# Draining the first pass of an external-attention block: who computes the last tiles' parts

## The chip, the cores and the metric

One core of a Trainium2 chip. The metric is the device time of one execution in microseconds, and lower is better. The engines are TensorE (PE in the profile, its weight loads PEld), VectorE (DVE), ScalarE (ACT), GpSimd (POOL) and SyncE (SP), which issues all DMAs of this kernel. All data are fp32.

## What is computed

```python
# x: (16, 64, 64, 512), C = 512 channels, K = 128 memory slots
h = group_norm(x, groups=32)                 # per sample, no affine part
q = einsum('bhwc,dc->bhwd', h, Wq) + bq
attn = einsum('bnc,kc->bnk', q, Mk)          # 4096 tokens a sample
attn = softmax(attn, axis=tokens)
attn = attn / (1e-9 + attn.sum(axis=slots))
o = einsum('bnk,ck->bnc', attn, Mv) + bv
o = batch_norm(o) * gamma + beta             # mean and variance over all samples
y = x + leaky_relu(o + h, 0.2)
```

The batch statistics of `o` need no pass over `o`: its mean follows from the sum of `attn` over all tokens, and its variance from `attn`'s Gram matrix (K x K, the sum of attn^T attn over all tokens). Both are complete only when the last token is through the first pass.

## The kernel before, in words

The 65,536 tokens are cut into 128 tiles of 512 tokens, 8 tiles to a sample ("batch" in the code). The first pass computes `attn` tile by tile, writes it to DRAM and accumulates its sum and its Gram matrix. The second pass reads x and `attn` again and computes y. Between the two lies a chain of small operations that makes the batch norm's factors.

The first pass is a software pipeline written out by hand: each engine has one loop `for s in range(STEPS)` (150 steps), and in step s it does each stage of the work for the tile `s - LAG` of that stage (`tile_at`, L259). Each engine's queue runs strictly in the order of its own loop; semaphores tie the engines together. Per tile:

- TensorE transposes x into PSUM (L468, step s = tile), ScalarE copies it to the `ring` (L698), VectorE takes the statistics (L915).
- Lag 9: of the last quarter of the channels, ScalarE makes `x_hl`'s hi part (L739, fp32r) and GpSimd the lo part, x - hi (L392), the last entry of GpSimd's step. Lag 10: TensorE computes the logits, three plain fp32 matmuls of 512 columns (L499) and three fp32r matmuls for the last quarter (L506), which wait for the lo part. VectorE takes the row maximum (L922). Lag 11: ScalarE takes the exponential (L685).
- Lag 18: the softmax factors come once a sample (L873, L690, L906, L909, L718), and every tile is scaled by them: on GpSimd (L386), for the last 8 tiles on ScalarE (L724).
- Lag 19: TensorE transposes the tile back (L524, four transposes). Lag 20: VectorE sums over the slots, inverts and multiplies (L881, L883, L886, L893) into one of three `attn` slots; SyncE writes the slot to DRAM (L299); GpSimd adds it to `attn_acc` (L368, 128x512). ScalarE makes `attn_hl`'s hi part (L732), and GpSimd the lo part (L374); in the last 8 tiles the odd tiles' lo part is VectorE's (L946).
- Lag 21: TensorE adds the tile to the Gram matrix, four fp32r matmuls with hi as the stationary and hi and lo as the moving operand, 256 columns (L531). Hi x hi and hi x lo come out side by side; lo x hi is the transpose of the latter and is added afterwards (L538, L958).

From step 128 on no new tile is transposed in. Steps 128 to 137 still compute logits, steps 138 to 148 only drain: transposes back, normalization, Gram matrix. The next sample's factors cannot be had until the last logits of that sample are there (step 137), so tile 120 is scaled only then.

Then comes the tail: VectorE brings the Gram matrix's parts to SBUF (L952, L953, L955, L958), TensorE sums `attn_acc` over the partitions once as a row and once as a column (L541 and L546, four plain fp32 matmuls each, over the four column blocks), the outer product of the mean is subtracted (L544, L964), the covariance is multiplied by Mv (L549, L968, L556), the mean too (L552), and `var_b` (L974) comes out. GpSimd takes its power -1/2 (L398), VectorE refines it and makes all factors (L829 to L989), and the second pass begins (L996, L563).

A plain fp32 matmul shows as two records in the profile, an fp32r matmul and a transpose as one.

Of the kernel before, what the change touches and what calls it, by code (L numbers as in the profile page):

```python
# [5 lines left out]
P = 128  # L6
F32 = mybir.dt.float32
F32R = mybir.dt.float32r
ALU = mybir.AluOpType
ACT = mybir.ActivationFunctionType  # L10
# [16 lines left out]
XSPLIT = 1  # L27
# [11 lines left out]
def gated_attention_kernel(nc, x, Wq, bq, Mk, Mv, bv, gamma, beta, out):  # L39
# [17 lines left out]
    with ExitStack() as ctx:  # L57
# [10 lines left out]
        attn_acc = sb("attn_acc", [P, 4 * K])  # L68
        AT = sb("AT", [P, CH, K])
# [123 lines left out]
        x_lo_ready = sem("x_lo_ready")  # L193
        lshift_ready = sem("lshift_ready")
# [21 lines left out]

        gram_parts = sem("gram_parts")
# [55 lines left out]
        def turn_bank(n):  # L273
            late = n + LAG_TURN - NS - 2
            return ps[:, 1, :] if late >= 0 and late % 2 == 0 else turn_b

# [61 lines left out]
        def _(pool):  # L338
# [17 lines left out]
            for s in range(STEPS):  # L356
# [6 lines left out]
                if n is not None:  # L363
                    q = n % ATTN_SLOTS
                    pool.wait_ge(attn_ready, n + 1)
                    if n >= 1:
                        pool.wait_ge(attn_added, n)
                    pool.tensor_tensor(attn_acc[:, :], attn_acc[:, :], attn[:, q, :], ALU.add).then_inc(attn_added, 1)  # L368
                    if n < NS - SB or n % 2 == 0:
                        pool.wait_ge(attn_hi_ready, n + 1)  # L370
                        if n > NS - SB:
                            pool.wait_ge(attn_lo_ready, n)
                        hl = attn_hl[:, n % 2, :, :, :]
                        pool.tensor_tensor(hl[:, :, 1, :], attn[:, q, :].rearrange("p (t k) -> p t k", t=4),  # L374
                                           hl[:, :, 0, :], ALU.subtract).then_inc(attn_lo_ready, 1)
# [7 lines left out]
                if n is not None and n < NS - SB:  # L383
# [6 lines left out]
                if n is not None:  # L390
# [33 lines left out]
        def _(pe):  # L424
# [28 lines left out]
            for s in range(STEPS):  # L453
# [33 lines left out]
                if n is not None:  # L487
# [15 lines left out]
                    pe.wait_ge(x_lo_ready, n + 1)  # L503
# [24 lines left out]
                if n is not None:  # L528
                    pe.wait_ge(attn_lo_ready, n + 1)
                    for t in range(4):  # L530
                        mm = pe.matmul(gram_b, attn_hl[:, n % 2, t, 0, :], attn_hl[:, n % 2, t, :, :],  # L531
                                       start=(n == 0 and t == 0), stop=(n == NS - 1 and t == 3), skip_group_check=True)
                    mm.then_inc(gram_done, 1)


            logit_b = ps[:, 4, :]
            pe.wait_ge(gram_parts, 1)
            pe.transpose(turn_b[:, 0:K], gram_hl, ident[:, :]).then_inc(gram_turned, 1)  # L538
            pe.wait_ge(attn_added, NS)
            for t in range(4):  # L540
                mm = pe.matmul(misc[0:1, 0:K], ones[:, 0:1], attn_acc[:, t * K:(t + 1) * K], start=(t == 0), stop=(t == 3))  # L541
            mm.then_inc(bn_psum, 1)
            pe.wait_ge(bn_sbuf, 1)
            pe.matmul(misc[:, 2 * K:3 * K], mrow[:, :], mrow[:, :], start=True, stop=True).then_inc(bn_psum, 1)  # L544
            for t in range(4):
                mm = pe.matmul(logit_b[:, 0:1], attn_acc[:, t * K:(t + 1) * K], ones[:, 0:1], start=(t == 0), stop=(t == 3))  # L546
            mm.then_inc(bn_psum, 1)
            pe.wait_ge(bn_sbuf, 2)
            pe.matmul(turn_b, cov, MvT[:, :], start=True, stop=True).then_inc(bn_psum, 1)  # L549
            pe.wait_ge(bn_sbuf, 3)  # L550
            for c in range(CH):
                mm = pe.matmul(logit_b[:, 8 + c:9 + c], MvT[:, c * P:(c + 1) * P], mcol[:, :], start=True, stop=True)  # L552
            mm.then_inc(bn_psum, 1)
            pe.wait_ge(bn_sbuf, 4)
# [122 lines left out]
        def _(act):  # L677
            for s in range(STEPS):
# [41 lines left out]
                if n is not None and n >= NS - SB:  # L720
                    q = n % SOFT
                    act.wait_ge(fscale_ready, B)
                    act.wait_ge(probs_ready, n)
                    act.activation(soft[:, q, :], soft[:, q, :], ACT.Identity, scale=fscale[:, (B - 1) % 2, n % SB:n % SB + 1])\  # L724
                       .then_inc(probs_ready, 1)

                n = tile_at(s, LAG_NORM)
                if n is not None:
# [80 lines left out]
        def _(dve):  # L809
# [52 lines left out]
            for s in range(STEPS):  # L862
# [14 lines left out]
                if n is not None:  # L877
# [10 lines left out]
                    if n >= ATTN_SLOTS:  # L888
# [3 lines left out]
                        dve.wait_ge(attn_lo_ready, n - ATTN_SLOTS + 1)  # L892
# [48 lines left out]
                n = tile_at(s, LAG_NORM)  # L941
                if n is not None and n >= NS - SB and n % 2:
                    hl = attn_hl[:, n % 2, :, :, :]
                    dve.wait_ge(attn_lo_ready, n)
                    dve.wait_ge(attn_hi_ready, n + 1)
                    dve.tensor_tensor(hl[:, :, 1, :], attn[:, n % ATTN_SLOTS, :].rearrange("p (t k) -> p t k", t=4),  # L946
                                      hl[:, :, 0, :], ALU.subtract).then_inc(attn_lo_ready, 1)

            dve.tensor_tensor(gstd[:, :, :], var_e[:, :, :], rstd[:, :, :], ALU.mult).then_inc(bn_self, 1)
            dve.wait_ge(gram_done, NS)  # L950
# [9 lines left out]
            logit_b = ps[:, 4, :]  # L960
            dve.wait_ge(bn_psum, 1)
            dve.tensor_scalar(mrow[:, :], misc[0:1, 0:K], 1.0 / NTOK, None, ALU.mult).then_inc(bn_sbuf, 1)
            dve.wait_ge(bn_psum, 2)
            dve.tensor_tensor(cov, gram, misc[:, 2 * K:3 * K], ALU.subtract).then_inc(bn_sbuf, 1)  # L964
            dve.wait_ge(bn_psum, 3)
            dve.tensor_scalar(mcol[:, :], logit_b[:, 0:1], 1.0 / NTOK, None, ALU.mult).then_inc(bn_sbuf, 1)
            dve.wait_ge(bn_psum, 4)
            dve.tensor_tensor(prod, turn_b, MvT[:, :], ALU.mult).then_inc(bn_sbuf, 1)  # L968
            dve.wait_ge(bn_psum, 5)
# [123 lines left out]
```

## Time and profile before

| | |
|---|---|
| three runs | 1635.4, 1635.63 (median), 1636.2 us |
| the profiled execution | 1634.49 us, its span 1632.5 us |
| granted TensorE clock, mean | 0.983 |
| PE busy | 1578.8 us (97%) |
| PEld busy | 1266.5 us (78%) |
| DVE busy | 1227.3 us (75%) |
| ACT busy | 943.6 us (58%) |
| POOL busy | 902.9 us (55%) |

The span runs from the first to the last recorded instruction; the execution's own time is 2.0 us longer. Busy shares are means over stages with different limits. A granted clock of 1.0 is 2.4 GHz, one of 0.5 is 1.2 GHz. In the slices of the page the first pass takes the first half; the one slice with a clock of 5 tenths and less work on every engine is the 21st, from 816 to 857 us, and the one before it shows 8.

### The profile page before, as it was taken

The numbers are of one execution on the slowest core, as the hardware profiler recorded it, in microseconds if no ns is written. First come the engines' busy times: TensorE is split into PE (matmuls) and PEld (weight loads), VectorE is DVE, ScalarE is ACT, GpSimd is POOL, SyncE is SP. The second block draws the span as 40 slices with busy tenths as digits, with TensorE's granted clock in tenths as the row PEclk, the third lists the DMA queues.
The fourth block names the chain that finished last, engine by engine and source line by source line (L and its number), as shares of the span: only waits on it lengthen the run. The fifth ranks groups of instructions, "written<-read, shape, count | busy, mean of one in ns | idle before, by whom it ended". The sixth has DMA issues, their size and how long they took to land.

```text
span 1632.5 us, 27913 instructions
## 1 busy us (share of the span) xinstructions
PE 1578.8 (97%) x10008; PEld 1266.5 (78%) x10008; DVE 1227.3 (75%) x2321; ACT 943.6 (58%) x1580; POOL 902.9 (55%) x705
## 2 busy tenths in 40 slices
PE   6999999999999999999879999999999999999997
PEld 6677777777777777776558888888888888888886
DVE  6688888888888888886646767777777767776776
ACT  5666666666666666665425555555555555555554
POOL 0267777777777777778833344334433444344332
PEclk9999999999999999999859999999999999999999
DMA  9666666666666666665626999999999999999994
GB/s 349 209 211 218 225 209 211 226 212 217 216 220 209 216 224 214 212 221 200 231 84 212 390 388 389 391 390 389 394 391 391 396 388 389 399 385 391 392 393 204
DMA packets 94057, 473.42 MB, mean 290 GB/s; under 512 B 10321, under 2 KB 11361, under 8 KB 44769
## 3 DMA queue, kind: packets, MB, share of 16 engines
q1 hardware_dynamic: 93920, 471.65, 78.2%
q8 instruction: 81, 1.33, 0.3%
q14 instruction: 56, 0.45, 0.1%
HBM read 303.83 MB, written 167.77 MB: 289 GB/s over the span
## 4 chain that ended last, share of the span: by engine, by line
PE 93%; issue 2%; DVE 2%; POOL 1%; DMA 1%; ACT 1%; SPq 0%; POOLq 0%; DVEq 0%; ACTq 0%
PE ps L499 20%; PE ps L468 13%; PE ps L632 8%; PE ps L616 7%; PE ps L506 5%; PE ps L604 5%; PE ps L605 4%; PE ps L607 4%; PE ps L606 4%; PE ps L637 4%; PE ps L635 4%; PE ps L636 4%; PE ps L592 3%; PE ps L531 3%; PE ps L524 3%
## 5 line engine op out<-in xcount | busy, mean ns | idle before, releaser
L418 POOL TENSOR_TENSOR stage<-ring,r_bc 128x1024 f32<-128x1024 f32 x128 | 305.4, 2386 | 459.4 <-DVE ps L1035 453.6
L915 DVE BATCH_NORM_STATS2 bnst<-ring 128x6 f32<-128x512 f32 x512 | 316.0, 679 | 56.5 <-ACT ring L698 56.4
L499 PE MATMUL ps<-ring,ATs 128*128 128x512 f32 x768 | 354.0, 597 | 0.6 <-ACT soft L685 0.5
L1035 DVE TENSOR_TENSOR ps<-ps,stage 128x512 f32<-128x512 f32 x256 | 177.8, 695 | 224.3 <-PE ps L607 224.3
L774 ACT ACTIVATE ps<-ps 128x512 f32<-128x512 f32 x256 | 149.0, 582 | 315.6 <-DVE ps L1035 315.6
L1041 DVE TENSOR_TENSOR ring<-ps,ring 128x1024 f32<-128x1024 f32 x256 | 300.4, 1215 | 3.6 <-ACT ps L774 3.6
L698 ACT ACTIVATE ring<-ps 128x1024 f32<-128x1024 f32 x256 | 248.1, 1021 | 54.6 <-PE ps L468 54.2
L468 PE MATMUL ps<-ident,stage 128*128 128x128 f32 x2048 | 246.5, 274 | 10.8 <-DMA stage<-in_x_dram 9.5
L468 PEld LDWEIGHTS ps<-ident,stage 128*128 128x128 f32 x2048 | 228.3, 141 | 12.9 <-issue 5.7
L499 PEld LDWEIGHTS ps<-ring,ATs 128*128 128x128 f32 x768 | 136.0, 190 | 124.0 <-issue 122.4
L768 ACT ACTIVATE stage<-ps,Tcol,rstd 128x512 f32<-128x512 f32 x256 | 199.6, 780 | 37.8 <-PE ps L637 23.2
L368 POOL TENSOR_TENSOR attn_acc<-attn_acc,attn 128x512 f32<-128x512 f32 x128 | 163.7, 1279 | 100.9 <-DVE attn L893 100.9
L685 ACT ACTIVATE soft<-ps,nmax 128x512 f32<-128x512 f32 x128 | 88.1, 688 | 224.0 <-DVE nmax L922 224.0
L374 POOL TENSOR_TENSOR attn_hl<-attn,attn_hl 128x512 fp32r<-128x512 f32 x124 | 159.4, 1286 | 68.3 <-ACT attn_hl L732 68.0
L392 POOL TENSOR_TENSOR x_hl<-ring,x_hl 128x512 fp32r<-128x512 f32 x128 | 165.1, 1290 | 27.3 <-ACT x_hl L739 27.1
L632 PE MATMUL ps<-ident,ring 128*128 128x128 f32 x1024 | 157.2, 276 | 12.2
L604 PE MATMUL ps<-Wt_hi,attnT_hi 128*128 128x256 f32 x512 | 158.4, 309 | 2.0 <-DVE ring L1041 2.0
L506 PE MATMUL ps<-x_hl,A_hl 128*128 128x512 f32 x384 | 158.7, 521 | 0.4 <-POOL x_hl L392 0.4
L616 PE MATMUL ps<-ident,stage 128*128 128x128 f32 x1024 | 153.5, 272 | 0.0
L605 PE MATMUL ps<-Wt_lo,attnT_hi 128*128 128x256 f32 x512 | 144.0, 281 | 0.0
L607 PE MATMUL ps<-Trow,neg_ones 128*128 128x256 f32 x512 | 143.5, 280 | 0.0
L606 PE MATMUL ps<-Wt_hi,attnT_lo 128*128 128x256 f32 x512 | 143.5, 280 | 0.0
(147 smaller groups left out, 2692.0 us busy)
## 6 DMA issues: line engine op xcount, KB each, us to landing
stage<-in_x_dram SPq DMA_DIRECT2D x128, 1024.0 KB, 5.1
ring<-in_x_dram SPq DMA_DIRECT2D x128, 1024.0 KB, 9.8
out_dram<-ring SPq DMA_DIRECT2D x128, 1024.0 KB, 7.4
attn_spill<-attn SPq DMA_DIRECT2D x128, 256.0 KB, 2.2
attn<-attn_spill SPq DMA_DIRECT2D x128, 256.0 KB, 9.9
ring<-in_L_conv_Wq_dram SPq DMA_DIRECT2D x1, 1024.0 KB, 8.4
ring<-in_L_conv_Mk_dram SPq DMA_DIRECT2D x1, 256.0 KB, 5.2
ring<-in_L_conv_Mv_dram SPq DMA_DIRECT2D x1, 256.0 KB, 4.3
```

What stands on the lines that cost most here:

```text
L418: pool.tensor_tensor(xr[:, i % 2, :, :], xt, r_bc[:, b % 2, :].unsqueeze(1).to_broadcast([P, 4, CC]), ALU.mult).then_inc(xr_ready, 1)
L468: mm = pe.transpose(xtb[:, c, t * P:(t + 1) * P], xs[:, s % STAGE, t, c * P:(c + 1) * P], ident[:, :])
L499: pe.matmul(bank, ATs[:, par, c, :], ring[:, n % X_SLOTS, c * ST:(c + 1) * ST], start=(c == 0), stop=False, skip_group_check=True)
L506: mm = pe.matmul(bank, A_hl[:, par, w, c, :], x_hl[:, n % 3, v, c, :], start=False, stop=(c == XSPLIT - 1 and w == 1), skip_group_check=True)
L604: pe.matmul(bank, attnT_hi[:, i % 3, tok], Wt_hi[:, :], start=(t == 0), stop=False, skip_group_check=True)
L605: pe.matmul(bank, attnT_hi[:, i % 3, tok], Wt_lo[:, :], start=False, stop=False, skip_group_check=True)
L606: pe.matmul(bank, attnT_lo[:, i % 3, tok], Wt_hi[:, :], start=False, stop=False, skip_group_check=True)
L616: mm = pe.transpose(half_b[:, h, 0, t, c * P:(c + 1) * P], zs[:, i % 2, c, (2 * h + t) * P:(2 * h + t + 1) * P], ident[:, :])
L632: pe.matmul(q_b[:, c, t * P:(t + 1) * P], xt, ident[:, :], is_transpose=True, start=(t == 0), stop=False, skip_group_check=True)
L698: act.activation(ring[:, s % X_SLOTS, 2 * h * ST:2 * (h + 1) * ST].rearrange("p (c n) -> p c n", c=2), xtb[:, 2 * h:2 * h + 2, :], ACT.Cop ...
L915: ins = dve.bn_stats(bnst[:, s // SB % 2, c, s % SB, :], ring[:, s % X_SLOTS, c * ST:(c + 1) * ST])
L1041: dve.tensor_tensor(xh, half_b[:, h, :, :, :].rearrange("p f t c -> p t f c"), xh, ALU.add).then_inc(y_ready[h], 1)
```

## The change

Five things, all in the last 16 tiles or behind them:

- The scaling of tiles 112 to 119 moves from GpSimd to ScalarE, where that of tiles 120 to 127 already is.
- The lo part of x for tiles 119, 121, 123, 125 and 127 moves from GpSimd to VectorE, at the end of VectorE's step, with a semaphore of its own (`x_lo_late`).
- For tiles 120 to 127 no hi and lo parts of `attn` are made. TensorE computes their part of the Gram matrix with four plain fp32 matmuls, 128 by 128 by 128, straight from the `attn` slot, into the hi x hi half. A slot is free for VectorE again when that matmul is done.
- VectorE folds `attn_acc` from 128x512 to 128x128 (`acc_sum`) as soon as the last add is done, so that the row and the column sum are one plain matmul each.
- In the tail, the row and the column sum and their scalings come before the Gram matrix's parts, and the mean times Mv comes before the covariance times Mv.

```diff
+        acc_sum = sb("acc_sum", [P, K])
...
+        LATE = [n for n in range(NS - LAG_XSPLIT, NS) if n % 2]
+        def split_done(n):
+            if n in LATE:
+                return x_lo_late, LATE.index(n) + 1
+            return x_lo_ready, n + 1 - sum(m < n for m in LATE)
...
  # GpSimd
-                    if n < NS - SB or n % 2 == 0:
+                    if n < NS - SB:
                         pool.wait_ge(attn_hi_ready, n + 1)
-                        if n > NS - SB:
-                            pool.wait_ge(attn_lo_ready, n)
...
                 n = tile_at(s, LAG_PROBS)
-                if n is not None and n < NS - SB:
+                if n is not None and n < NS - 2 * SB:
...
                 n = tile_at(s, LAG_XSPLIT)
-                if n is not None:
+                if n is not None and n not in LATE:
...
  # TensorE
-                    pe.wait_ge(x_lo_ready, n + 1)
+                    pe.wait_ge(*split_done(n))
...
-                    pe.wait_ge(attn_lo_ready, n + 1)
-                    for t in range(4):
-                        mm = pe.matmul(gram_b, attn_hl[:, n % 2, t, 0, :], attn_hl[:, n % 2, t, :, :],
-                                       start=(n == 0 and t == 0), stop=(n == NS - 1 and t == 3), skip_group_check=True)
+                    if n < NS - SB:
+                        pe.wait_ge(attn_lo_ready, n + 1)
+                        for t in range(4):
+                            mm = pe.matmul(gram_b, attn_hl[:, n % 2, t, 0, :], attn_hl[:, n % 2, t, :, :],
+                                           start=(n == 0 and t == 0), stop=False, skip_group_check=True)
+                    else:
+                        pe.wait_ge(attn_ready, n + 1)
+                        for t in range(4):
+                            part = attn[:, n % ATTN_SLOTS, t * K:(t + 1) * K]
+                            mm = pe.matmul(gram_b[:, 0:K], part, part, start=False, stop=(n == NS - 1 and t == 3),
+                                           skip_group_check=True)
                     mm.then_inc(gram_done, 1)
...
+            pe.wait_ge(acc_summed, 1)
+            pe.matmul(misc[0:1, 0:K], ones[:, 0:1], acc_sum[:, :], start=True, stop=True).then_inc(bn_psum, 1)
+            pe.matmul(logit_b[:, 0:1], acc_sum[:, :], ones[:, 0:1], start=True, stop=True).then_inc(bn_psum, 1)
             pe.wait_ge(gram_parts, 1)
             pe.transpose(turn_b[:, 0:K], gram_hl, ident[:, :]).then_inc(gram_turned, 1)
-            pe.wait_ge(attn_added, NS)
-            for t in range(4):
-                mm = pe.matmul(misc[0:1, 0:K], ones[:, 0:1], attn_acc[:, t * K:(t + 1) * K], start=(t == 0), stop=(t == 3))
-            mm.then_inc(bn_psum, 1)
             pe.wait_ge(bn_sbuf, 1)
             pe.matmul(misc[:, 2 * K:3 * K], mrow[:, :], mrow[:, :], start=True, stop=True).then_inc(bn_psum, 1)
-            for t in range(4):
-                mm = pe.matmul(logit_b[:, 0:1], attn_acc[:, t * K:(t + 1) * K], ones[:, 0:1], start=(t == 0), stop=(t == 3))
-            mm.then_inc(bn_psum, 1)
             pe.wait_ge(bn_sbuf, 2)
-            pe.matmul(turn_b, cov, MvT[:, :], start=True, stop=True).then_inc(bn_psum, 1)
-            pe.wait_ge(bn_sbuf, 3)
             for c in range(CH):
                 mm = pe.matmul(logit_b[:, 8 + c:9 + c], MvT[:, c * P:(c + 1) * P], mcol[:, :], start=True, stop=True)
             mm.then_inc(bn_psum, 1)
+            pe.wait_ge(bn_sbuf, 3)
+            pe.matmul(turn_b, cov, MvT[:, :], start=True, stop=True).then_inc(bn_psum, 1)
...
  # ScalarE
-                if n is not None and n >= NS - SB:
+                if n is not None and n >= NS - 2 * SB:
...
                 n = tile_at(s, LAG_NORM)
-                if n is not None:
+                if n is not None and n < NS - SB:
                     act.wait_ge(attn_ready, n + 1)
...
  # VectorE
-                        dve.wait_ge(attn_lo_ready, n - ATTN_SLOTS + 1)
+                        if n - ATTN_SLOTS < NS - SB:
+                            dve.wait_ge(attn_lo_ready, n - ATTN_SLOTS + 1)
+                        else:
+                            dve.wait_ge(gram_done, n - ATTN_SLOTS + 1)
...
-                n = tile_at(s, LAG_NORM)
-                if n is not None and n >= NS - SB and n % 2:
-                    hl = attn_hl[:, n % 2, :, :, :]
-                    dve.wait_ge(attn_lo_ready, n)
-                    dve.wait_ge(attn_hi_ready, n + 1)
-                    dve.tensor_tensor(hl[:, :, 1, :], attn[:, n % ATTN_SLOTS, :].rearrange("p (t k) -> p t k", t=4),
-                                      hl[:, :, 0, :], ALU.subtract).then_inc(attn_lo_ready, 1)
+                n = tile_at(s, LAG_XSPLIT)
+                if n is not None and n in LATE:
+                    dve.wait_ge(x_hi_ready, n + 1)
+                    dve.tensor_tensor(x_hl[:, n % 3, 1, :, :].rearrange("p c n -> p (c n)"),
+                                      ring[:, n % X_SLOTS, (CH - XSPLIT) * ST:CH * ST],
+                                      x_hl[:, n % 3, 0, :, :].rearrange("p c n -> p (c n)"), ALU.subtract)\
+                       .then_inc(x_lo_late, 1)
...
+            dve.wait_ge(attn_added, NS)
+            dve.tensor_reduce(acc_sum[:, :], attn_acc[:, :].rearrange("p (t k) -> p k t", t=4), AX.X, ALU.add).then_inc(acc_summed, 1)
+            logit_b = ps[:, 4, :]
+            dve.wait_ge(bn_psum, 1)
+            dve.tensor_scalar(mrow[:, :], misc[0:1, 0:K], 1.0 / NTOK, None, ALU.mult).then_inc(bn_sbuf, 1)
+            dve.wait_ge(bn_psum, 2)
+            dve.tensor_scalar(mcol[:, :], logit_b[:, 0:1], 1.0 / NTOK, None, ALU.mult).then_inc(bn_sbuf, 1)
             dve.wait_ge(gram_done, NS)
```

The other lines of VectorE's tail are the same operations in the new order.

## Rows read from the trace of the kernel before

**Rows 1.** Busy us by stage: length, PE, PEld, DVE, ACT, POOL; granted clock, DMA share, GB/s.
```profile
767.55:797.30 29.75, 29.75 (x114) 16.49 (x113) 15.63 (x42) 12.99 (x27) 29.75 (x28) 1.00 0.87 296
797.30:830.00 32.70, 20.72 (x89) 16.64 (x87) 24.81 (x61) 12.36 (x22) 22.16 (x19) 0.57 0.37 131
830.39:840.81 10.42, 9.98 (x37) 7.38 (x37) 2.46 (x9) 0.00 (x0) 0.00 (x0) 0.50 0.58 197
```

**Rows 2.** Timeline of VectorE: the row maxima of tiles 120 and 127.
```profile
766.84 0.69 DVE L922 TENSOR_REDUCE nmax<-ps 128x1 f32<-128x512 f32 x1 [2.73 <-PE ps L506]
...
797.49 0.69 DVE L922 TENSOR_REDUCE nmax<-ps 128x1 f32<-128x512 f32 x1 [1.95 <-PE ps L506]
```

**Rows 3.** Timeline of all engines in one step of the first stage (start, us).
```profile
778.84 1.30 POOL L368 TENSOR_TENSOR attn_acc<-attn_acc,attn 128x512 f32<-128x512 f32 x1
778.96 0.53 PEld L506 LDWEIGHTS ps<-x_hl,A_hl 128*128 128x128 f32 x3 [0.75 <-POOL x_hl L392]
...
779.76 0.60 PE L524 MATMUL ps<-ident,soft 128*128 128x128 f32 x4
...
779.96 0.69 DVE L922 TENSOR_REDUCE nmax<-ps 128x1 f32<-128x512 f32 x1 [1.95 <-PE ps L506]
780.09 1.30 POOL L374 TENSOR_TENSOR attn_hl<-attn,attn_hl 128x512 fp32r<-128x512 f32 x1
...
780.67 2.74 PE L499 MATMUL ps<-ring,ATs 128*128 128x512 f32 x6
```

**Rows 4.** Timeline of TensorE in a step in which nothing held up L499 to L524.
```profile
741.10 2.74 PE L499 MATMUL ps<-ring,ATs 128*128 128x512 f32 x6
...
744.38 0.60 PE L524 MATMUL ps<-ident,soft 128*128 128x128 f32 x4
```

**Rows 5.** Timeline of TensorE in the second stage: transposes and Gram matmuls.
```profile
806.96 1.05 PE L524 MATMUL ps<-ident,soft 128*128 128x128 f32 x4
...
809.42 1.05 PE L524 MATMUL ps<-ident,soft 128*128 128x128 f32 x4
810.19 1.22 PE L531 MATMUL ps<-attn_hl 128*128 128x256 f32 x4
...
828.79 1.22 PE L531 MATMUL ps<-attn_hl 128*128 128x256 f32 x4 [0.56 <-DVE attn_hl L946]
```

**Rows 6.** The chain that ended last, third stage (start, us, what).
```profile
833.89 1.80 PE ps L546 x8
...
837.61 1.50 PE ps L552 x8
...
840.85 0.17 DVE var_b L974
```

**Rows 7.** Timeline of GpSimd and VectorE around one lo part on VectorE.
```profile
808.31 1.28 POOL L368 TENSOR_TENSOR attn_acc<-attn_acc,attn 128x512 f32<-128x512 f32 x1
808.39 1.75 DVE L946 TENSOR_TENSOR attn_hl<-attn,attn_hl 128x512 fp32r<-128x512 f32 x1 [0.96 <-POOL attn_hl L374]
```

**Rows 8.** Timeline of VectorE: two tiles of the second stage back to back.
```profile
800.39 0.67 DVE L881 TENSOR_REDUCE tsum<-ps 128x4 f32<-128x512 f32 x1
...
801.51 0.69 DVE L893 TENSOR_TENSOR attn<-ps,tinv 128x512 f32<-128x512 f32 x1
802.40 0.69 DVE L881 TENSOR_REDUCE tsum<-ps 128x4 f32<-128x512 f32 x1 [0.20 <-PE ps L524]
```

**Rows 9.** Timeline of TensorE in the setup: four plain fp32 matmuls, 128x128 by 128.
```profile
26.89 1.06 PE L445 MATMUL ps<-ring 128*128 128x128 f32 x8
```

**Rows 10.** Busy time around the changes of the granted clock (columns as in rows 1).
```profile
798.37:802.40 4.03, 1.88 (x12) 1.35 (x12) 3.59 (x16) 2.68 (x7) 2.74 (x4) 0.96 0.87 279
803.48:811.41 7.93, 7.16 (x28) 5.95 (x28) 5.36 (x13) 2.83 (x5) 6.11 (x5) 0.50 0.28 107
848.20:853.20 5.00, 5.00 (x19) 3.78 (x20) 1.16 (x2) 2.58 (x6) 4.57 (x4) 0.50 0.00 0
853.00:854.00 1.00, 1.00 (x9) 1.00 (x9) 0.03 (x1) 0.37 (x1) 1.00 (x1) 0.88 0.00 0
```

More of the change, by code:

```diff
@@ L193, in gated_attention_kernel @@
         x_lo_ready = sem("x_lo_ready")
+        x_lo_late = sem("x_lo_late")
         lshift_ready = sem("lshift_ready")
@@ L215, in gated_attention_kernel @@
         attn_spilled = [sem(f"attn_spilled{i}") for i in range(ATTN_SLOTS)]
+        acc_summed = sem("acc_summed")
         gram_parts = sem("gram_parts")
@@ L719, in _ @@
                        .then_inc(fscale_ready, 1)
-                if n is not None and n >= NS - SB:
+                if n is not None and n >= NS - 2 * SB:
                     q = n % SOFT
-                    act.wait_ge(fscale_ready, B)
+                    act.wait_ge(fscale_ready, n // SB + 1)
                     act.wait_ge(probs_ready, n)
-                    act.activation(soft[:, q, :], soft[:, q, :], ACT.Identity, scale=fscale[:, (B - 1) % 2, n % SB:n % SB + 1])\
+                    act.activation(soft[:, q, :], soft[:, q, :], ACT.Identity, scale=fscale[:, n // SB % 2, n % SB:n % SB + 1])\
                        .then_inc(probs_ready, 1)
                 n = tile_at(s, LAG_NORM)
-                if n is not None:
+                if n is not None and n < NS - SB:
                     act.wait_ge(attn_ready, n + 1)
@@ L959, in _ @@
             dve.wait_ge(gram_parts, 4)
[L960 to L963, printed above, removed]
+            dve.wait_ge(bn_psum, 3)
             dve.tensor_tensor(cov, gram, misc[:, 2 * K:3 * K], ALU.subtract).then_inc(bn_sbuf, 1)
-            dve.wait_ge(bn_psum, 3)
-            dve.tensor_scalar(mcol[:, :], logit_b[:, 0:1], 1.0 / NTOK, None, ALU.mult).then_inc(bn_sbuf, 1)
+            dve.wait_ge(bn_psum, 5)
+            dve.tensor_tensor(prod, turn_b, MvT[:, :], ALU.mult).then_inc(bn_sbuf, 1)
             dve.wait_ge(bn_psum, 4)
-            dve.tensor_tensor(prod, turn_b, MvT[:, :], ALU.mult).then_inc(bn_sbuf, 1)
-            dve.wait_ge(bn_psum, 5)
             dve.tensor_tensor(omean[:, :], logit_b[:, 8:8 + CH], vcol[:, 1, :], ALU.add).then_inc(bn_self, 1)
```

## The prediction

> **What bounds the kernel now.** I went from the busy time by stage to the order of instructions inside a stage, and then to the chain that ended last. The change touches only the end of the first pass: three stages with different limits. In the first (last transposes to last logits, 767.55 to 797.30) GpSimd is busy for all of its 29.75 us and TensorE's clock is at its full level [rows 1]. Seven steps take 797.49 - 766.84 = 30.65 us there, 4.38 us each [rows 2]. One step shows why: GpSimd's x-lo comes last in its queue, and TensorE's L506 has its weights loaded only once it is done [rows 3]. Left alone, TensorE needs 3.28 us from L499 to L524 [rows 4] and 0.91 from L524 to the next L499 [rows 3], so 4.19 us: only 0.19 lies between GpSimd's pace and TensorE's. In the second stage (to 830) TensorE is busy for 20.72 of 32.70 us, on average at 0.57 of its clock, so mostly at 1.2 GHz [rows 1]. The Gram matmuls of two tiles are paired: from 810.19 (tile 121) to 828.79 (tile 127) six tiles take 18.60 us, 3.1 each [rows 5]. The loop is GpSimd's add and lo, then VectorE's lo (L946), which holds up the next tile's normalization. The third stage is the chain of small operations to var_b at 840.85 [rows 6], TensorE busy for 9.98 of 10.42 us at 1.2 GHz [rows 1].
>
> **The change, part by part.**
>
> *Scaling on ACT, tiles 112 to 119; x-lo on VectorE, tiles 119 to 127 odd.* GpSimd's need per pair of steps falls from 8.76 us by two scalings (0.6 each, what 4.38 leaves beside three operations of 1.25) and one x-lo (1.25), to 6.3 us. The scaling itself is hidden: ScalarE is free for more than half of this stage (12.99 of 29.75 us busy [rows 1]) and has it ready a step ahead. If this were all, TensorE's 4.19 would rule and seven steps give 1.3 us. But x-lo now stands in VectorE's queue in front of the next tile's sums. Such an operation (two SBUF operands, 128x512) is seen four times in L946: it started 0.08 us after a GpSimd add of 1.28 and took 1.75, ending 0.55 after that add [rows 7], while the multiply of the same size from PSUM takes 0.69 [rows 8]. I read it as waiting for the running GpSimd operation to end and then 0.55 of its own. Let nmax of an even tile start at T. GpSimd starts its add when its x-lo ends, T - 1.0 (L506 to nmax is 1.00 [rows 3]), and its attn lo at T + 0.25 (operations follow each other 1.25 apart [rows 3]), until T + 1.5. VectorE's x-lo is reached at T + 0.7, ends at T + 2.05; sums to multiply take 1.81 [rows 8], to T + 3.9; then add, lo, and the even x-lo on GpSimd, 3.75, to T + 7.7; L506, and the next even nmax 1.0 later: T + 8.75. That is the pair as it is now, 2 x 4.38. So the stage gains nothing except in its last step, which ends with TensorE's own pace: 0.3 us. From below, if L946's 1.75 is the operation's own time, each of three pairs grows by 0.4: 1.1 us lost instead of 0.3 won. The upper bound is 1.3. I take 0.3, from the row that shows this very kind of operation.
> The Trainium skill has a rule for this pair of engines (SBUF — State Buffer, section SBUF: two separate sides): a VectorE operation with two SBUF inputs and a GpSimd operation that reads SBUF share a port pair under an exclusive lock, and the later one waits for the earlier to finish. By that rule the stage gains 0.3 us; by L946's row read as a fixed 1.75 it loses 1.1. The start 0.08 behind GpSimd's and the end 0.55 behind it agree with the rule.
>
> *Gram matrix in plain fp32, tiles 120 to 127.* Removed: eight hi copies on ScalarE, four lo on GpSimd, four on VectorE (1.75 each), and every wait on them. TensorE then waits only for the multiply. Added: four plain matmuls in place of four fp32r, counted as eight in the records. Eight such at 1.2 GHz take 1.80 us [rows 6] with one moving column; I take 1.75 spacing also for 128 columns, since eight with 128x128 on both sides take 1.06 at full clock including their tail [rows 9]. The transposes before a Gram matmul take 0.77 at 1.2 GHz (809.42 to 810.19 [rows 5]). So a tile costs TensorE 2.52 us at 1.2 GHz and about 1.4 at 2.4 GHz, VectorE 2.01 [rows 8], GpSimd one add of 1.25. Spills have three slots of 2 us or more each, as now.
> With the clock low: transposes of tile 122 at 806.96 - 0.3 = 806.66 [rows 5], Gram of 120 at 807.43, of 125 at 820.03 (5 x 2.52), of 127 at 823.53 (2 x 1.75), against 828.79: 5.3 us earlier.
>
> *attn's sum folded on VectorE, and the order of the tail.* The fold waits for GpSimd's last add (1.3 us behind the last multiply) and costs about 0.69, the price of a reduction of this size [rows 8]; at the low clock it is covered by the last two Gram matmuls. The tail changes so: one x8 group becomes x2 (-1.35) and another x2 ahead of the chain (-1.80 + 0.45), each x8 being 1.80 [rows 6]; L552 (1.50) moves off the place behind L549 and into that of the second group (no net change at that end: -1.50 + 1.50), which bares VectorE's multiply of 0.69 and its start (+0.8); the scalings of both sums now stand ahead of the Gram parts (+0.2). Sum -1.7; the drawn-out order gives -1.9, I take -1.8. The last Gram matmul is 0.73 longer. var_b comes at 840.85 - 5.3 + 0.7 - 1.8 = 834.5: **6.4 us** if the clock stays low.
>
> *TensorE's clock.* This decides the size. From 803.48 to 811.41 TensorE was busy 7.16 of 7.93 us, with small waits in every tile, and stayed at 0.50; from 848.20 to 853.20 it was busy without a break and rose (0.88 in the microsecond from 853); it fell after 798.37 to 802.40, with 1.88 of 4.03 busy [rows 10]. Against a rise: 830.39 to 840.81 had 9.98 of 10.42 and stayed low [rows 1], but with stationary or moving operands of one column. The new drain is unbroken from gram 119 on, full 128x128 operands: I expect the rise some 5 us in, near 811.
> The Trainium skill (TensorE: Matmul & The Clock Gate, Part 1: The HAM clock gate) says that the default is the throttled clock and that sustained matmul activity releases it. By it the drain gains 10.5 us; by 803.48 to 811.41 read as a pattern for any near-full stretch, 6.4. The rise in rows 10 agrees with it.
> With the rise VectorE rules: transposes of 124 at 811.7, sums from 812.3, then 3 x 2.01, last multiply ready at 820.1 (818.3 + 1.81), last add 821.4, fold 822.15. From the last Gram matmul's end to var_b it is now 840.85 - 830.0 (828.79 + 1.22 [rows 5, 6]) = 10.8, less 1.8: 9.0 at the low clock, now counted from the fold's end, which is the later, so 831.2 and a gain of 9.6. All of the tail's TensorE work (some 6.9 us) at full clock would halve: 827.8, a gain of 13. But VectorE's pace leaves TensorE busy about 1.3 of 2.0 us, and the tail less; I let a third of those 3.4 us be kept: a gain of **10.5 us**. Behind var_b nothing is changed: the same instructions, at the low clock.
>
> **The sum.** Profiled execution: 1634.49 - 10.5 = 1624.0 (span 1632.5, 2.0 us around it). The median of the runs shown is 1.1 above that execution, so 1635.6 - 10.5 = 1625.1.
>
> **Rivals.**
> A. *The clock stays at 1.2 GHz through the drain.* For it: 7.9 us at 90% busy and 10.4 at 96% without a rise. Against: 848.20 to 853.20. TensorE then bounds the drain at 2.52 per tile. 1635.6 - 6.4 = 1629.2. Chance 0.27.
> B. *The waits of x-lo on VectorE cost their fixed 1.75*, or the fold or a spill is bared. 1.4 us less gain on top of A: 1630.6. Chance 0.05.
> C. *Plain fp32 makes TensorE the bound and the kernel slower.* One place, the eight Gram groups. At g us each, Gram of 127 starts at 807.43 + 7g + 5 x 0.77 and ends g later; with the tail's 1.8 off, the end is unchanged at g = 2.6, and 0.2% later (3.3 us) at g = 3.0. If load and pass of 128 columns each took their time one after the other, g would be 2 x 1.75 = 3.5: the last Gram ends at 839.3, 9.3 later than now, less 1.8 and 0.3: 1642.8. Against: 1.06 for eight at full clock [rows 9]. Chance 0.03.
> D. *The change doesn't do what it says*: the wait for attn's multiply is itself late through its slots (three, freed by spill and add), so that the pace of 3.1 us stays. Only the tail's 1.8 and 0.3 are won: 1633.5. Against: VectorE runs tiles at 2.01 when nothing holds it [rows 8]. Chance 0.03.
>
> **How the numbers follow.** Likeliest, at 0.62, is the rise: 1625.1, its own range 1622.6 to 1627.1 (gain 13 to 8.5, the latter with a fall of the clock before the last tiles). The range reaches from 1621.8 (0.8 more for where the clock rises in the second pass) to 1630.7, the end of A and B. 0.2% is 3.3 us, about what a measurement can tell from no change: faster 0.94, same 0.03, slower 0.03.
>
> **What would show it.** Right: the seven steps still near 4.35 us, x-lo on VectorE over 1 us long; no wait for GpSimd at the Gram line of the last batch; granted clock 1.0 somewhere between 811 and 822; drain tiles 2.5 us apart and then 2.0; var_b near 830. Wrong: a clock of 0.50 throughout; tiles more than 2.6 apart; Gram groups of over 2 us; a wait for a spill; or steps of 4.2 before the drain, which would mean that x-lo waited for nothing.

## The result and the profile after

The changed kernel takes 1622.36 us (median of 6 runs, 1621.19 to 1624.65) against 1635.47 (6 runs, 1631.55 to 1636.2): a ratio of 0.9925, interval 0.9912 to 0.9937. The forecast was 1625.1 in a range from 1621.8 to 1630.7. Its profiled execution took 1622.96 us with a span of 1621.3, 11.2 less than before.

The busy time by stage in the changed kernel, cut as [rows 1] (length; PE, PEld, DVE, ACT, POOL; granted clock, DMA share, GB/s), with single microseconds around two changes of the clock:

```profile
767.72:796.80 29.08, 29.07 (x114) 16.84 (x113) 20.64 (x46) 16.88 (x34) 19.61 (x17) 1.00 0.88 300
808.00:809.00 1.00, 1.00 (x7) 1.00 (x7) 0.90 (x5) 0.00 (x0) 0.25 (x1) 0.54 0.45 170
809.00:810.00 1.00, 1.00 (x11) 1.00 (x10) 0.77 (x2) 0.00 (x0) 0.56 (x1) 1.00 0.00 0
822.00:823.00 1.00, 1.00 (x5) 0.74 (x5) 0.85 (x4) 0.00 (x0) 0.00 (x0) 0.78 1.01 320
823.00:824.00 1.00, 1.00 (x7) 1.00 (x6) 0.12 (x1) 0.00 (x0) 0.00 (x0) 0.50 0.91 311
797.30:819.60 22.30, 17.50 (x117) 15.52 (x115) 17.67 (x57) 7.87 (x14) 16.79 (x14) 0.85 0.47 174
819.60:829.10 9.50, 7.03 (x25) 4.80 (x25) 3.64 (x11) 0.00 (x0) 0.12 (x1) 0.66 0.78 255
```

GpSimd went from 29.75 us busy to 19.61 in the first stage, and that stage hardly became shorter. The drain went from 32.7 us to 22.3. The clock rose just before 809 and fell again between 822 and 823.

The timeline of the changed kernel around x-lo on VectorE (L961) and at both ends of the first stage; L939 is the row maximum, tiles 120 and 127 [rows 2, 7]:

```profile
767.01 0.69 DVE L939 TENSOR_REDUCE nmax<-ps 128x1 f32<-128x512 f32 x1 [2.64 <-PE ps L516]
767.10 1.27 POOL L384 TENSOR_TENSOR attn_hl<-attn,attn_hl 128x512 fp32r<-128x512 f32 x1
...
767.68 1.25 DVE L961 TENSOR_TENSOR x_hl<-ring,x_hl 128x512 fp32r<-128x512 f32 x1
...
796.97 0.69 DVE L939 TENSOR_REDUCE nmax<-ps 128x1 f32<-128x512 f32 x1 [0.47 <-PE ps L516]
```

x-lo begins 0.58 us into GpSimd's operation and ends at 768.93, 0.56 after it: the same 0.55 as in [rows 7], with a shorter wait. In the middle of the stage it takes up to 1.38 us.

The drain and the tail of the changed kernel: the multiply (L910), the plain Gram matmul (L549), the fold (L968), the mean times Mv (L564), var_b (L993), answering to [rows 5, 6, 8]:

```profile
807.29 1.83 PE L549 MATMUL ps<-attn 128*128 128x128 f32 x8
808.67 0.69 DVE L910 TENSOR_TENSOR attn<-ps,tinv 128x512 f32<-128x512 f32 x1
809.40 1.06 PE L549 MATMUL ps<-attn 128*128 128x128 f32 x8
...
815.94 0.69 DVE L910 TENSOR_TENSOR attn<-ps,tinv 128x512 f32<-128x512 f32 x1
...
817.68 0.69 DVE L910 TENSOR_TENSOR attn<-ps,tinv 128x512 f32<-128x512 f32 x1
818.42 1.16 PE L549 MATMUL ps<-attn 128*128 128x128 f32 x8 [0.58 <-DVE attn L910]
...
819.75 1.02 DVE L968 TENSOR_REDUCE acc_sum<-attn_acc 128x128 f32<-128x512 f32 x1 [1.25 <-POOL attn_acc L380]
820.82 0.38 PE L556 MATMUL ps<-acc_sum,ones 128*1 128x128 f32 x2 [1.24 <-DVE acc_sum L968]
...
822.65 1.87 PE L564 MATMUL ps<-mcol,MvT 128*128 128x1 f32 x8
...
829.12 0.16 DVE L993 TENSOR_SCALAR var_b<-ps 128x4 f32<-128x4 f32 x1 [1.70 <-PE ps L570]
```

A Gram group takes 1.83 us at the low clock and 1.06 at the full one. The last tiles are 1.74 us apart (815.94, 817.68) instead of 3.1 on average, and from 809 on TensorE waits in the drain for VectorE alone. The fold is bare: TensorE waits 1.24 us for it.

The hand-over is what steps 138 and 139 do, in which the last sample's factors are made and TensorE waits. Four marks are used from here on. "Logits": from the row maximum of tile 120 to that of 127. "Drain": from there to the last Gram matmul. "Tail": from there to var_b. "Rest": from the scaled MvT (3.4 us behind var_b in every run) to the end of the span. All in us, from the profiled execution of each kernel; the last two columns are the median time and the ratio to the kernel before in the same comparison, with its interval.

| kernel | logits | drain | tail | rest | median | ratio |
|---|---|---|---|---|---|---|
| before | 30.65 | 31.30 | 12.06 | 788.3 | 1635.47 | 1 |
| changed | 29.96 | 21.45 | 10.70 | 788.8 | 1622.36 | 0.9925 (0.9912, 0.9937) |
| Gram matmuls alone | 30.66 | 21.42 | 7.58 | 788.4 | 1621.93 | 0.9931 (0.9916, 0.9946) |
| no plain Gram | 29.92 | 31.00 | 10.29 | 789.3 | 1633.0 | 0.9993 (0.9983, 1.0002) |
| x-lo on GpSimd | 29.21 | 21.94 | 9.97 | 789.6 | 1623.5 | 0.9938 (0.9923, 0.9953) |
| quarter Gram | 29.95 | 21.13 | 11.54 | 788.5 | 1623.78 | 0.9939 (0.9925, 0.9954) |
| old tail | 29.93 | 21.51 | 10.30 | 789.3 | 1624.29 | 0.9936 (0.9921, 0.9951) |
| filled tail | 29.92 | 21.90 | 10.39 | 787.4 | 1621.38 | 0.9913 (0.9896, 0.9929) |
| filled, all | 29.94 | 20.23 | 8.95 | 787.1 | 1618.04 | 0.9899 (0.9884, 0.9914) |
| filled, x-lo on GpSimd | 29.21 | 20.24 | 8.13 | 785.9 | 1617.98 | 0.9895 (0.9880, 0.9909) |
| light fillers | 29.91 | 21.95 | 10.28 | 790.4 | 1625.48 | 0.9951 (0.9936, 0.9966) |
| filled, mean too | 29.22 | 20.26 | 8.83 | 786.1 | 1618.06 | 0.9906 (0.9890, 0.9923) |
| filled, no plain Gram | 29.96 | 32.08 | 8.05 | 786.4 | 1630.08 | 0.9977 (0.9968, 0.9986) |

The change's 11.2 us in the profiled executions are thus 9.85 in the drain, 1.36 in the tail and 0.69 in the logits, less 0.2 at the start of the stage and 0.5 in the rest.

What lies ahead of the row maximum of tile 120 is in no mark. In the setup nothing was changed, and yet that row comes at 766.6 to 767.1 us in five of the thirteen profiled executions and at 768.2 to 768.8 in the other eight. The difference arises in the setup: from 15 to 20 us the granted clock is 1.00 in the five and 0.66 or 0.67 in seven of the eight. These are the busy times from 15 to 20 us in the changed kernel and in the one with the Gram matmuls alone:

```profile
15.00:20.00 5.00, 4.65 (x41) 4.46 (x41) 2.46 (x4) 2.53 (x3) 0.00 (x0) 1.00 1.02 419
15.00:20.00 5.00, 4.82 (x27) 4.63 (x28) 1.83 (x3) 2.05 (x2) 0.00 (x0) 0.66 1.00 370
```

The executions of before and of the changed kernel are both among the five. Only the profiled executions show this; where medians of four runs differ by less than 1.5 us, the marks say more than the medians do.

### The profile page after: what moved, and what is told of

The parts are those of the page before. It is cut to its first block, busy times and chain, and to the rows that moved or that the text cites. A ratio compares the mean times of both kernels' runs of the same rounds, so it can differ in the third digit from the quotient of the medians.

```text
span 1621.3 us, 27931 instructions
## 1 busy us (share of the span) xinstructions
PE 1572.2 (97%) x10028; PEld 1262.8 (78%) x10028; DVE 1227.2 (76%) x2323; ACT 943.8 (58%) x1580; POOL 887.4 (55%) x688
## 4 chain that ended last, share of the span: by engine, by line
PE 94%; DVE 2%; issue 1%; POOL 1%; DMA 1%; ACT 1%; SPq 0%; DVEq 0%; POOLq 0%; ACTq 0%
PE ps L509 20%; PE ps L478 13%; PE ps L646 8%; PE ps L630 7%; PE ps L516 5%; PE ps L618 5%; PE ps L619 4%; PE ps L621 4%; PE ps L620 4%; PE ps L651 4%; PE ps L649 4%; PE ps L650 4%; PE ps L606 4%; PE ps L542 3%; PE ps L534 3%
## 5 line engine op out<-in xcount | busy, mean ns | idle before, releaser
L384 POOL TENSOR_TENSOR attn_hl<-attn,attn_hl 128x512 fp32r<-128x512 f32 x120 | 154.2, 1285 | 68.0 <-ACT attn_hl L746 67.7
L402 POOL TENSOR_TENSOR x_hl<-ring,x_hl 128x512 fp32r<-128x512 f32 x123 | 158.7, 1290 | 27.2 <-ACT x_hl L753 27.1
L646 PE MATMUL ps<-ident,ring 128*128 128x128 f32 x1024 | 157.2, 276 | 12.3
```

Of the source, the lines that this page charges most:

```text
L646: pe.matmul(q_b[:, c, t * P:(t + 1) * P], xt, ident[:, :], is_transpose=True, start=(t == 0), stop=False, skip_group_check=True)
```

## The experiments

**Which part does it?** First one part alone, on the kernel before: the third of the five. The Gram group of tiles 120 to 127 and the slot's wait are as in the change, no hi and lo parts are made for these tiles, and nothing else differs.

```diff
-                    pe.wait_ge(attn_lo_ready, n + 1)
+                    if n < NS - SB:
...
+                        pe.wait_ge(attn_ready, n + 1)
```

> The kernel before with one part of the change: the plain fp32 Gram matmuls of tiles 120 to 127 and no hi and lo of attn for them. Marks: row maximum of tile 127 to var_b takes 43.4 us in the kernel before and 32.2 in the changed one. Theory 1 (the waits on the lo parts were the drain's pace, and TensorE, now busy without a break, gets its full clock): the clock rises in the drain, the last tiles are 1.74 us apart, row maximum to var_b takes 33 to 34 us, and the kernel gains about 10 us. Rival (the new order of the tail and the fold are the larger part): 37 us or more, a gain of 6 at most, and the clock may stay at 0.5.

Measured: 1621.93 us, as short as the whole change. Drain 21.42. The row maximum to var_b took 29.0, shorter than the 33 to 34 expected, because the clock held at 1.0 through the old tail, up to 828. (Its row maximum of tile 120 comes 1.5 us later than in the changed kernel, from the setup; from there to the end it is 2.8 us shorter.) Then the opposite, all parts but this one:

```diff
-                    if n < NS - SB:
-                        pe.wait_ge(attn_lo_ready, n + 1)
...
+                    pe.wait_ge(attn_lo_ready, n + 1)
```

> The changed kernel with the hi and lo Gram matmuls of the kernel before, for all tiles. Theory 1: the drain is that of before, 3.1 us a tile, clock 0.5; row maximum of tile 127 to var_b takes 43.4 - 1.8 = 41.6 us; with 0.7 us from the stage before, the gain over the kernel before is 2.5 us. Rival (the tail and the moves to ScalarE and VectorE are the larger part): 37 us or less and a gain of 6 or more.

Measured: 1633.0 us, a ratio of 0.9993 whose interval holds 1. The marks show 0.73 won in the logits, 0.3 in the drain and 1.77 in the tail (to var_b 41.3, expected 41.6); in this execution the rest is 1.1 longer. The other parts give nothing that the times can tell.

**x-lo's place.** Only the list of late tiles is emptied; the scaling stays on ScalarE.

```diff
-        LATE = [n for n in range(NS - LAG_XSPLIT, NS) if n % 2]
+        LATE = []
```

> The changed kernel with x-lo of all tiles on GpSimd; the scaling stays on ScalarE. Theory 1 (x-lo on VectorE waits for the running GpSimd operation and holds up the next tile's sums, and this takes the place of GpSimd's old load): the steps become 4.19 us, TensorE's own pace, and the row maxima of tiles 120 and 127 are 29.3 us apart instead of 29.96 in the changed kernel and 30.65 before: 0.6 us faster than the changed kernel. Rival (moving x-lo was needed, GpSimd in order is the limit): 30 us or more, and the run is as long as the changed kernel or longer.

Two neighbouring rows of the row maximum in that kernel's timeline, tiles 126 and 127:

```profile
793.75 0.69 DVE L939 TENSOR_REDUCE nmax<-ps 128x1 f32<-128x512 f32 x1 [1.75 <-PE ps L516]
797.92 0.69 DVE L939 TENSOR_REDUCE nmax<-ps 128x1 f32<-128x512 f32 x1 [1.75 <-PE ps L516]
```

4.17 us a step, all seven alike: TensorE's own pace, and the logits took 29.21 as expected. With the scaling moved and x-lo left on GpSimd, 1.44 us are won against the kernel before; with x-lo moved too, 0.69. So moving x-lo gave back about half of what moving the scaling had won. The time, 1623.5, can't be told from the changed kernel's (the intervals overlap, and the drain gave 0.5 back), so the second half of the expectation, 0.6 us less in total, was not shown.

**Waits or clock?** In the next kernel three of the four Gram matmuls of tiles 120 to 127 are left out.

```diff
-                        for t in range(4):
+                        for t in (3,):
                             part = attn[:, n % ATTN_SLOTS, t * K:(t + 1) * K]
```

> The changed kernel with one of the four plain Gram matmuls for each of tiles 120 to 127 (the other three are left out, so the Gram matrix misses three quarters of these tiles). TensorE then has 1.2 us of work a tile at the low clock. Theory 1: the clock stays at 0.5, yet tiles are 1.74 us apart, VectorE's pace, from tile 122 on, so the last Gram matmul starts about 1 us earlier than in the changed kernel; the tail is all at the low clock and 0.7 us longer; total within 1 us of the changed kernel. Rival (the gain is the clock itself, full speed of TensorE in drain and tail): with the clock at 0.5 the run is 3 us or more longer than the changed kernel.

Its busy time by stage:

```profile
805.00:810.00 5.00, 4.61 (x22) 4.21 (x22) 2.75 (x9) 3.38 (x5) 4.25 (x4) 0.50 0.28 105
811.00:819.00 8.00, 3.78 (x26) 2.92 (x26) 7.48 (x25) 0.00 (x0) 6.11 (x5) 1.00 0.42 155
```

The pace was 1.74 us from tile 122 on, as expected, but the clock rose all the same, near 810, and stayed at 1.0 with TensorE busy for 3.78 of 8 us. So this run does not part the two, and the rise did not need the whole of the Gram work. (In the run with no plain Gram matmuls the clock rose too, to 1.00 from 810 to 812 and again from 824 to 826, and fell again each time.) The last Gram matmul came 0.3 us earlier, not 1. The total, 1623.78, is 1.4 over the changed kernel's, with intervals that overlap.

The clean separation came later: hi and lo Gram matmuls, with the clock held up from outside. The fillers are transposes of a constant, 0.12 us each at full clock, into a bank that nothing reads.

```diff
+            def filler(k):
+                for i in range(k):
+                    pe.transpose(ps[:, 3, (i % 4) * P:(i % 4 + 1) * P], ones[:, :], ident[:, :])
...
+                    if s >= NS + 10:
+                        filler(9 if s >= NS + 13 else 6)
                     pe.wait_ge(attn_lo_ready, n + 1)
```

> The changed kernel with the hi and lo Gram matmuls of before, and fillers in the hand-over, before every Gram matmul of the drain and in the tail, so that the clock stays at 1.0. It parts the Gram matrix's gain into the waits and the clock. Theory 1 (the waits on the lo parts set the drain's pace): row maximum of tile 127 to the last Gram matmul stays at 28 to 31 us, and only the tail gains: to var_b 36 to 38 us, 3 to 5 us less than without the fillers. Rival (the clock alone made the drain shorter): the last Gram matmul comes at 24 us or less.

Its busy time over the drain, and three rows of VectorE's timeline in it:

```profile
803.00:826.00 23.00, 16.72 (x135) 14.94 (x133) 17.90 (x43) 9.04 (x15) 15.89 (x13) 1.00 0.25 92
```

```profile
819.81 0.69 DVE L913 TENSOR_TENSOR attn<-ps,tinv 128x512 f32<-128x512 f32 x1
821.40 1.75 DVE L966 TENSOR_TENSOR attn_hl<-attn,attn_hl 128x512 fp32r<-128x512 f32 x1 [0.90 <-POOL attn_hl L386]
824.20 0.69 DVE L913 TENSOR_TENSOR attn<-ps,tinv 128x512 f32<-128x512 f32 x1
```

With the clock at 1.00 for all of 23 us, the tiles still came 4.39 and 1.74 us apart in turn, as without fillers (4.36 and 1.74). The last multiply began 27.7 us behind the row maximum, against 27.6. (The last Gram matmul itself is 1.1 later, behind nine fillers, at 32.1 us where 28 to 31 were expected.) The fillers did not hide a gain of the clock: from 806 us on VectorE waited in the drain for nothing but the lo part from GpSimd, 1.90 us the first time and 0.87 to 0.90 after that. The drain was set by the lo parts on GpSimd and VectorE, not by the clock. To var_b it took 40.1 us where 36 to 38 were expected: the clock fell for some microseconds at 827 and at 834, and the tail won only 2.2. The total is 1630.08 us. The run with all fillers, below, has the plain Gram matmuls and its clock held up in the drain likewise, and takes 1618.04: 12.0 us less, and 10.3 less by the four marks. So the plain matmuls are worth that much without any help of the clock in the drain.

**What the clock is worth.** Three runs on the changed kernel with fillers where TensorE was idle.

```diff
+            filler(9)
             pe.wait_ge(acc_summed, 1)
...
+            filler(5)
             pe.wait_ge(bn_sbuf, 4)
...
+            filler(28)
             def token_weights():
```

> The changed kernel with work added on TensorE alone: transposes of a constant into a PSUM bank that nothing reads, 9 before the wait for the fold, 5 before L570's wait and 28 before the second pass's first wait, where TensorE stood idle. They take no input and give no output. Clock theory (the tail's length is set by the granted clock, which fell in the changed kernel at 822.3, behind 1.2 us of idle time, and not in the run with the Gram matmuls alone): the clock stays at 1.0 through the tail, last Gram matmul to var_b takes 7.5 to 8.3 us instead of 10.7, and the kernel is 2 to 4 us shorter than the changed one. Rival (the clock's level in the tail is chance, or the second pass, near the DMAs' limit, gives nothing back of what it gets earlier): within 1 us of the changed kernel, or slower where the 28 transposes are in the way.

Measured: 1621.38, a ratio within the changed kernel's interval; the clock fell at 823 all the same, so the tail was 10.39 and not 7.5 to 8.3, and the 2 to 4 us expected did not come. Only the rest was 1.4 shorter.

With fillers in the hand-over as well:

```diff
+                if s == NS + 11:
+                    filler(9)
                 n = tile_at(s, LAG_TURN)
...
+                    if s in (NS + 10, NS + 11):
+                        filler(8 if s == NS + 11 else 6)
                     if n < NS - SB:
```

> As the run with the filled tail, with such transposes also in steps 138 and 139 (6 before the Gram matmul of tile 117, 9 before the transposes of tile 120, 8 before the Gram matmul of tile 118), where the clock fell in the changed kernel. Clock theory: the granted clock is 1.0 from the logits to the second pass; row maximum of tile 127 to var_b takes 27 to 29 us instead of 32.2, and the kernel is 3 to 6 us shorter than the changed one. Rival: the clock falls in spite of it, or its level is worth nothing: within 1 us.

Measured: 1618.04, 4.3 us under the changed kernel's median, the drain 1.2 shorter, the tail 1.75 and the rest 1.7. The row maximum to var_b took 29.2. The clock held through the hand-over and the drain, but not up to the second pass as expected: it was at 0.50 from 823 to just before 830. The next run replaces the transposes by one-column matmuls (one for about two):

```diff
-                    pe.transpose(ps[:, 3, (i % 4) * P:(i % 4 + 1) * P], ones[:, :], ident[:, :])
+                    pe.matmul(ps[:, 3, i % 4:i % 4 + 1], ident[:, :], ones[:, 0:1], start=True, stop=True)
```

> The run with all fillers, each two transposes replaced by one plain fp32 matmul with a single moving column at the same places (3, 4, 4, 4, 2 and 14 of them). TensorE's records then fill the same idle times. If work of that kind holds TensorE's clock as the transposes did, the run is as long as the one with all fillers, 4 us under the changed kernel. If the clock does not follow from a busy record alone (it fell at 823 in the runs with fillers, in the middle of eight one-column matmuls), it falls at 802 to 803 and again in the tail as in the changed kernel, and the run is as long as the changed kernel, or up to 3 us longer for the 14 that then run at the low clock before the second pass.

The hand-over by stage, first with light fillers, then with transposes. Both pairs of rows start 0.69 us behind the row maximum of tile 127 (798.31 and 796.63):

```profile
799.00:804.00 5.00, 4.15 (x36) 3.90 (x34) 4.58 (x19) 3.61 (x9) 3.72 (x4) 1.00 0.87 302
804.00:809.00 5.00, 4.20 (x18) 3.80 (x19) 2.74 (x10) 4.26 (x7) 4.75 (x5) 0.55 0.36 136
```

```profile
797.32:802.32 5.00, 4.54 (x37) 3.82 (x35) 4.57 (x19) 3.61 (x9) 3.75 (x4) 1.00 0.86 315
802.32:807.32 5.00, 3.41 (x27) 3.17 (x28) 3.56 (x13) 4.26 (x7) 4.86 (x5) 1.00 0.41 150
```

TensorE is busy for 4.15 of 5 us with light fillers and for 4.54 with transposes. In the next 5 us the clock is 0.55 with light fillers, and 1.00 with transposes, though TensorE is then busy for only 3.41 us. The light fillers cost: 1625.48, and the rest is 1.6 longer.

**The shortest.** All fillers, x-lo on GpSimd (`LATE = []`):

> The run with all fillers, and x-lo of all tiles on GpSimd as in the kernel with x-lo back there (29.2 us from the row maximum of tile 120 to that of 127 instead of 29.96). Clock theory: 0.7 us less before the drain, so the shortest of all, 4 to 6 us under the changed kernel. Rival (what is won before the drain is lost in it, GpSimd being later there, as the run with x-lo on GpSimd hinted with 21.9 us to the last Gram matmul instead of 21.5): no different from the run with all fillers.

Measured: 1617.98 us (1615.38 to 1619.04), ratio 0.9895, shorter than both kernels. In the profiled execution the clock never fell between the logits and the second pass. Against the run with all fillers the logits won 0.7, but the medians are equal. The four marks together are 2.7 us shorter; this execution's row maximum of tile 120 came 1.7 us later, from the setup. Last, two transposes before each of the mean's four matmuls:

```diff
             for c in range(CH):
+                filler(2)
                 mm = pe.matmul(logit_b[:, 8 + c:9 + c], MvT[:, c * P:(c + 1) * P], mcol[:, :], start=True, stop=True)
```

> The shortest run so far (all fillers, x-lo on GpSimd) with two more transposes before each of the four one-column matmuls of the mean, 0.9 us of TensorE's time at the full clock. If the one-column matmuls are what lets the clock fall in the tail, it now holds to the second pass in every run: row maximum of tile 127 to var_b 28.4 + 0.9 = 29.3 us, the times closer together, the median 0 to 1 us from the run before. If not, the clock falls there now and then as before and the median is 1 us longer.

Measured: 1618.06 us, with four runs from 1617.79 to 1618.15 where the run before spread over 3.7 us. The mean granted clock was 0.998 in each of the four, against 0.995 to 0.999 in the run before, and in the profiled execution it was 1.00 from the logits to the second pass. Four runs each are few, but the wanted steadiness is there, at the price of 0.7 in the tail.

**The old tail**, with everything else changed (the two tail sections of before, put back whole):

> The changed kernel with the tail of before: no fold on VectorE, four matmuls for each sum, the old order. Theory from the run with the Gram matmuls alone (fold and order save 1.8 us at the low clock, and about nothing at the full one, where the fold is bared for 1.2 us behind the last add): row maximum of tile 127 to var_b takes 29 us if the clock holds and 34 if it falls; total within 1 us of the changed kernel. Rival (fold and order are worth their 2 us at any clock): 2 us longer than the changed kernel at the same clock.

Measured: 1624.29, ratio 0.9936, inside the overlap with the changed kernel. To var_b 31.8 us, against 32.2, and in both kernels the clock fell 25 to 26 us behind the row maximum, within the tail. Not the 29 or 34 expected: the clock fell half-way. Fold and order are worth 1.8 us where the whole tail is at the low clock (12.06 against 10.29) and nothing here. Where the whole tail is at the full clock the old one is the shorter: 7.58 in the run with the Gram matmuls alone against 8.13 in the shortest run, which is the changed tail with fillers.

## Why the prediction was right, and where it was off

- *GpSimd's relief buys nothing because x-lo waits on VectorE.* Right: 0.69 us against 0.3, and emptying the list brought the 4.17 us steps. x-lo took 1.25 to 1.38, as the sum had it (1.35). The size was off by small terms along the loop: GpSimd's lo began 0.12 us behind the row maximum and not 0.25, and VectorE's sums began 0.07 to 0.08 before the recorded end of x-lo. So a pair of steps took 8.57 to 8.63 us, not 8.75. The Trainium skill's rule on the shared port pair (SBUF — State Buffer, SBUF: two separate sides), by which the later one waits for the earlier to finish, agrees: each x-lo ended about 0.55 us behind GpSimd's operation.
- *Plain fp32 takes the waits out of the drain.* Right, and as far as the times can tell it is the whole gain. A group at the low clock took 1.83 with its tail (spacing 1.67; 1.75 was taken), at the full one 1.06 as in [rows 9]. Rival C and rival D are out. Rival B is out for x-lo (its price there, three pairs at 0.4 less the last step's 0.3, is a loss of 0.9 and not 1.1); the bare fold that it also names did come, and stands in the forecast's own sum.
- *The clock rises in the drain.* It did, at 809 and not near 811, so rival A is out. The reason given was too narrow: it rose with a quarter of the Gram work too, and for some microseconds with the hi and lo matmuls. The Trainium skill (TensorE: Matmul & The Clock Gate, Part 1: The HAM clock gate) says that sustained matmul activity releases the throttle; the rise in the changed kernel agrees with it, behind 803 to 809 with TensorE busy for 5.6 of 6 us. No run here holds the clock down with the full Gram work. An estimate from the rows of the changed kernel: tile 122 came 2.46 us behind tile 121 at the low clock, and the five tiles behind it took 9.0 us (808.67 to 817.68); at 2.46 each they would have taken 12.3. So some 3.3 us of the drain's 9.85 hang on the clock's rise, and the rest on the waits alone.
- *VectorE's pace.* The term was mis-sized: 2.01 a tile was read from [rows 8], where 0.20 of it was a wait for TensorE. Unhindered it is 1.74, since the next sums then begin 0.08 before the recorded end of the multiply. The last Gram matmul came 21.45 us behind the row maximum and not 23.0 (820.15 less 797.2). Of these 1.5 us the pace gave 0.8 (three tiles at 0.27); the other 0.7 was won before tile 124, where the clock had risen sooner. With 1.5 more in the drain and 0.4 more in the logits, 0.5 less in the tail, and 0.2 and 0.5 lost at the start and in the rest, 10.5 predicted became 11.2 in the profiled executions. The medians are 13.1 apart, 12.3 by the ratio. (The forecast's own terms, 9.6 and a third of 3.4, add up to 10.7; it states 10.5.)
- *The fold.* 1.02 us and not 0.69, bare in the fast drain as said.
- *The tail.* From the last Gram matmul's start it took 10.70, where 820.15 to 830.35 had meant 10.2. That a part of it would be at full clock was right; that "nothing is changed behind var_b" is true of the code, but the clock's state there is worth about 1.5 us: 787.4 or less in every run with transposes as fillers, 788.3 or more in all others.

## What to carry to other kernels

When two engines pass small pieces back and forth in a drain, look first for work that exists only to make another engine's operation cheaper: where that engine is idle anyway, the dear form of the operation, with no preparation, removes the waits. Before moving an operation from one engine to the next, read what it will stand in front of in the new queue, and what it will wait for there. Take an engine's pace from tiles in which it waited for nothing.

## What the runs showed that was not expected

- The clock also fell in stretches in which TensorE had hardly been idle. With one-column matmuls as fillers in the hand-over, TensorE busy for 4.15 of 5 us, it went to 0.55; with transposes it held at 1.00. All four runs with transposes there held it through the hand-over, and in the other nine it fell 4.6 to 8.4 us behind the row maximum of tile 127.
- That the one-column matmuls of the mean bring it down in the tail is not shown. With transposes in the tail and x-lo on VectorE it fell at 823.4, within these eight records, in the run with the filled tail, but at 823.0, 0.9 us behind them, in the run with all fillers. It stayed at 1.00 with two transposes before each, and without them in the profiled execution with x-lo on GpSimd; and in the run with the Gram matmuls alone it stayed there through three such groups (824.30 to 828).
- The clock was at 1.00 for 8 us with TensorE busy for 3.78 of them (quarter Gram), and did not fall in them. What makes it fall or rise at a given moment was not settled.
- The clock at the start of the second pass counts: the rest was 785.9 to 787.4 us with it up, 788.3 to 790.4 without.
